# A selective scan: output tiles turned behind the loop, the skip term through TensorE, and a rebuilt front

## What was changed

The output tiles of all batches are turned after the last scan, through four banks, and added to x and stored there. The skip term is added in the accumulator banks by four products per batch with a diagonal matrix of D, at steps 40 to 43 of a batch. The ring of scaled tiles has six places instead of four. In the front the taps read the projection straight from PSUM, the first of them on ScalarE; the bias of the dt product is a row of it; the product is made twice, once for the abs and once for the relu; and VectorE takes over the sums and products that GpSimd had. The batches' projections are interleaved with what follows them.

```diff
-    ZS = 4
-    YZ_AT, OUT_AT, X1_AT = 7, 8, 13
+    ZS = 6
+    YZ_AT, SKIP_AT = 7, 40
+    DK = DR + 1
...
-        x_pad = sb("x_pad", [P, ET, TAPS - 1 + L])
         delta = sb("delta", [P, B, ET, L])
         du = sb("du", [P, B, ET, L])
+        u = sb("u", [P, B, ET, L])
         sz = sb("sz", [P, B, ET, L])
-        dusz = sb("dusz", [P, B, ET, L])
         b_ring = sb("b_ring", [P, 2, ROWS, L])
...
-        u = du
         xs = drive
+        sp_w = drive
         sp_l = state
-        sp_r = b_ring
-        ctxs = zc[:].rearrange("p (r c) l -> p r c l", r=2)
-        ones_off = zc
-        u_d = x_pad[:].rearrange("p e l -> p (e l)")[:, 0:ET * L].rearrange("p (e l) -> p e l", e=ET)
+        ctxs = zc[:, 0:2 * CT].rearrange("p (r c) l -> p r c l", r=2)
...
+        out_bank = decay + turned
...
-            for b in range(B):
-                skip_of(b)
-                sum_of(b)
-                if b:
-                    du_of(b - 1)
-            du_of(B - 1)
-            pool.wait_ge(du_done, 2 * B)
...
+                if n == 0:
+                    pool.wait_ge(du_done, b + 1)
+                if g < 2:
+                    pool.wait_ge(lost_done, B - 1 + g)
...
-            def pad_of(b, e):
+            def tap_of(b, e):
                 act.wait_ge(inproj_done, ET * b + e + 1)
-                if b:
-                    act.wait_ge(tap_added, TAPS * (ET * (b - 1) + e + 1))
-                nc.scalar.activation(x_pad[:, e, TAPS - 1:], acc[e][:], ACT.Copy).then_inc(x_pad_done, 1)
+                nc.scalar.activation(u[:, b, e, :], acc[e][:], ACT.Copy, scale=cols[:, 1 + TAPS, e:e + 1]).then_inc(tap_begun, 1)
...
+            def abs_of(b):
...
+                    nc.scalar.activation(delta[:, b, e, :], decay[e % 2][:], ACT.Abs).then_inc(abs_done, 1)
...
+                    act.wait_ge(lost_done, b - 1)
+                nc.scalar.activation(sp_w[:, b % 2], delta[:, b], ACT.Copy, bias=1.0).then_inc(w_done, 1)
+                if b >= 2:
+                    act.wait_ge(delta_done, b - 1)
+                nc.scalar.activation(sp_l[:, b % 2], delta[:, b], ACT.Ln, bias=1.0).then_inc(ln_done, 1)
...
+            for b in range(B):
                 for e in range(ET):
-                    if b < B:
-                        pad_of(b, e)
-                    if b:
-                        u_of(b - 1, e)
+                    tap_of(b, e)
+                    if e:
+                        u_of(b, e - 1)
+                    elif b:
+                        u_of(b - 1, ET - 1)
                 if b:
+                    proj_of(b - 1)
                     sz_of(b - 1)
-            proj_of(0)
-            u_d_of(0)
+                    c_of(b - 1)
+                    abs_of(b - 1)
+            u_of(B - 1, ET - 1)
+            proj_of(B - 1)
+            sz_of(B - 1)
+            c_of(B - 1)
+            for b in range(B - 1):
+                exp_of(b)
+            abs_of(B - 1)
+            exp_of(B - 1)
             for b in range(B):
-                if b + 1 < B:
-                    proj_of(b + 1)
-                relu_of(b)
-                c_of(b)
-                if b:
-                    ln_of(b - 1)
-                exp_of(b)
-                if b + 1 < B:
-                    u_d_of(b + 1)
-            ln_of(B - 1)
-            act.wait_ge(delta_done, B)
-            act.wait_ge(c_done, B)
+                ln_of(b)
...
+            def taps_of(b, e):
+                dve.wait_ge(tap_begun, ET * b + e + 1)
+                for k in range(1, TAPS):
+                    if k > 1:
+                        dve.wait_ge(tap_added, (TAPS - 1) * (ET * b + e) + k - 1)
+                    nc.vector.scalar_tensor_tensor(u[:, b, e, k:], acc[e][:, 0:L - k], cols[:, 1 + TAPS - k, e:e + 1], u[:, b, e, k:],
+                                                   ALU.mult, ALU.add).then_inc(tap_added, 1)
+
             def stats_of(b):
...
+                dve.wait_ge(w_done, b + 1)
+                dve.wait_ge(ln_done, b + 1)
+                nc.vector.scalar_tensor_tensor(delta[:, b], sp_w[:, b % 2], 1.0, delta[:, b], ALU.subtract, ALU.subtract)\
+                    .then_inc(lost_done, 1)
+                for e in range(ET):
+                    dve.wait_ge(dt_again, ET * b + e + 1)
+                    nc.vector.scalar_tensor_tensor(sp_l[:, b % 2, e, :], acc[e][:], 0.0, sp_l[:, b % 2, e, :], ALU.max, ALU.add)\
+                        .then_inc(sum_done, 1)
+                dve.wait_ge(lost_done, b + 1)
+                dve.wait_ge(sum_done, ET * (b + 1))
+                nc.vector.tensor_tensor(delta[:, b], sp_l[:, b % 2], delta[:, b], ALU.subtract).then_inc(delta_done, 1)
+                dve.wait_ge(delta_done, b + 1)
+                nc.vector.tensor_tensor(du[:, b], delta[:, b], u[:, b], ALU.mult).then_inc(du_done, 1)
...
             def x1_of(b, i):
-                if i == 0:
-                    dve.wait_ge(x_again, 16 * (b + 1))
+                if b == 0 and i == 0:
+                    dve.wait_ge(x_again[0], 16 * (B - 1))
+                if b == B - 1 and i == 0:
+                    dve.wait_ge(x_again[1], 16)
                 dve.wait_ge(out_done, LT * b + i + 1)
-                nc.vector.scalar_tensor_tensor(delta[:, b, i, :], turned[place["out", LT * b + i] % 2][:], tanh_g[:, 0:1], delta[:, b, i, :],
+                nc.vector.scalar_tensor_tensor(delta[:, b, i, :], out_bank[(LT * b + i) % 4][:], tanh_g[:, 0:1], delta[:, b, i, :],
                                                ALU.mult, ALU.add).then_inc(x1_done, 1)
...
             for b in range(B):
-                stats_of(b)
                 for e in range(ET):
                     taps_of(b, e)
-            dve.wait_ge(tanh_done, 1)
-            dve.wait_ge(inproj_done, ET * B)
+                stats_of(b)
+            dve.wait_ge(u_done, ET * B)
             for b in range(B):
                 delta_of(b)
+            dve.wait_ge(tanh_done, 1)
             for k in range(B * TILES):
                 scan_of(k)
                 b, local = divmod(k, TILES)
                 if b and local == YZ_AT:
                     yz_of(b - 1)
-                if b and local >= X1_AT and (local - X1_AT) % 2 == 0 and (local - X1_AT) // 2 < LT:
-                    x1_of(b - 1, (local - X1_AT) // 2)
             yz_of(B - 1)
-            for i in range(LT):
-                x1_of(B - 1, i)
+            for b in range(B):
+                for i in range(LT):
+                    x1_of(b, i)
...
+
+            def dt_of(bank, b, e):
+                return nc.tensor.matmul(bank[:], w_dt[:, e * P:(e + 1) * P], proj[0:DK, b, :], start=True, stop=True)
...
+                    if ET * b + e >= 2:
+                        pe.wait_ge(abs_done, ET * b + e - 1)
+                    dt_of(decay[e % 2], b, e).then_inc(dt_done, 1)
...
+            def skip(b, e):
+                nc.tensor.matmul(acc[e][:], d_diag[:, e, :], u[:, b, e, :], start=False, stop=False, skip_group_check=True)
+
             def out_turn(b, i):
+                at = LT * b + i
                 if i == 0:
                     pe.wait_ge(yz_done, ET * (b + 1))
-                    pe.wait_ge(dusz_done, 2 * (b + 1))
-                dst = ring_bank(("out", LT * b + i))
+                if at >= 4:
+                    pe.wait_ge(x1_done, at - 3)
                 for e in range(ET):
-                    nc.tensor.matmul(dst[:, e * P:(e + 1) * P], sz[:, b, e, i * P:(i + 1) * P], ident[:], is_transpose=True,
-                                     start=(e == 0), stop=False, skip_group_check=True)
-                    mm = nc.tensor.matmul(dst[:, e * P:(e + 1) * P], dusz[:, b, e, i * P:(i + 1) * P], ident[:], is_transpose=True,
-                                          start=False, stop=(e == ET - 1), skip_group_check=True)
+                    mm = nc.tensor.transpose(out_bank[at % 4][:, e * P:(e + 1) * P], sz[:, b, e, i * P:(i + 1) * P], ident[:])
                 mm.then_inc(out_done, 1)
 
-            pe.wait_ge(proj_done, B)
-            pe.wait_ge(relu_done, 2 * ET * B)
+            pe.wait_ge(w_in_in, 16)
+            inproj_of(0)
+            pe.wait_ge(consts, 16 * CONSTS)
+            for b in range(B):
+                if b + 1 < B:
+                    inproj_of(b + 1)
+                xproj_of(b)
+                turn_proj(b)
+            pe.wait_ge(tap_added, (TAPS - 1) * ET * B)
+            for b in range(B):
+                for e in range(ET):
+                    if b:
+                        pe.wait_ge(sum_done, ET * (b - 1) + e + 1)
+                    dt_of(acc[e], b, e).then_inc(dt_again, 1)
+            pe.wait_ge(a_done, 2 + ET)
+            pe.wait_ge(c_done, B)
+            pe.wait_ge(sum_done, ET * B)
             turn(0)
             turn(1)
             for j in range(B * TILES):
@@ -543,10 +501,11 @@
                     turn(j + 2)
                 add(j)
                 b, local = divmod(j, TILES)
```

(95 more changed lines are left out.)

62 lines of the change are left out of this document (21 added, 41 removed).

## The computation

```python
x = jnp.einsum('ed,bld->bel', in_proj_w, hidden_states)     # hidden_states = ctx_1024
xc = jax.lax.conv_general_dilated(xp, conv_w[:, None, :], ...)   # 4 causal taps per channel
u = jax.nn.silu(xc + conv_b[None, :, None])
x_dbl = jnp.einsum('ke,bel->bkl', x_proj_w, u)              # 16 dt rows, 16 B rows, 16 C rows
delta = jax.nn.softplus(jnp.einsum('er,brl->bel', dt_proj_w, dt_lo) + dt_proj_b[None, :, None])
A = -jnp.exp(A_log)
def step(state, xs):
    dA = jnp.exp(d_t[..., None] * A)
    state = state * dA + (d_t * u_t)[..., None] * B_t[:, None, :]
    y_t = jnp.einsum('ben,bn->be', state, C_t)
y = y + D[None, :, None] * u
y = y * jax.nn.silu(z)                                      # z = layernorm(x)
x = x + jnp.tanh(g_xattn[0]) * y
```

## Where the time went without the edit

| what | value |
|---|---|
| time, median of 3 runs (range) | 1558.78 us (1557.79 to 1562.18) |
| profiled execution | 1555.39 us, span 1553.6 us |
| VectorE scans, L430, x256 | 296.8 us busy |
| GpSimd drive tiles, L263, x128 | 299.1 us busy, 2369 ns each |
| ScalarE decay and scaled tiles, L329 and L336 | 199.2 and 196.5 us busy |
| busy tenths of DVE, slices 1 to 16 of 40 | 6733599589597686 |
| granted TensorE clock, slices 1 to 16 | 9765599799798897 |
| DMA, GB/s: the first 40 us, and the fastest slice | 151 and 243 |

### Profiler output for the unedited kernel

How to read it: one execution, slowest core, us unless ns; L and a number is a source line. 1 busy time by engine, 2 the same in 40 slices (tenths; PEclk the granted TensorE clock), 3 DMA queues, 4 the chain that set the end, 5 groups by cost and what they waited for, 6 DMA issues and landing times. The chain is left out here.

```text
span 1553.6 us, 20021 instructions
## 1 busy us (share of the span) xinstructions
PE 1252.1 (81%) x7106; PEld 736.9 (47%) x7107; DVE 877.1 (56%) x1246; ACT 647.6 (42%) x1109; POOL 603.4 (39%) x366
## 2 busy tenths in 40 slices
PE   6571099688697784997789847999999999999998
PEld 2120077566576672443666623344445444544443
DVE  6733599589597686663465545655454335343222
ACT  4576199589496683253344333241112012101000
POOL 1136999588496652755787221000100010000000
PEclk9765599799798897898899968999999999999999
DMA  4000112022121107657556454221210030000000
GB/s 156 30 2 0 54 55 82 27 82 82 26 84 55 55 32 243 210 122 172 167 183 190 143 187 136 81 65 34 83 63 1 0 97 26 1 1 28 0 0 28
DMA packets 50590, 119.75 MB, mean 77 GB/s; under 512 B 8158, under 2 KB 9388, under 8 KB 48336
## 3 DMA queue, kind: packets, MB, share of 16 engines
q1 hardware_dynamic: 41504, 91.70, 18.1%
q0 software_dynamic: 9008, 27.02, 6.3%
HBM read 87.30 MB, written 31.40 MB: 76 GB/s over the span
## 5 line engine op out<-in xcount | busy, mean ns | idle before, releaser
L263 POOL TENSOR_TENSOR s_drive<-s_du,s_b_ring 128x1024 f32<-128x1024 f32 x128 | 299.1, 2369 | 79.6 <-DVE s_state L430 78.2
L430 DVE TENSOR_TENSOR_SCAN s_state<-scan_decay,s_drive 128x512 f32<-128x512 f32 x256 | 296.8, 1212 | 26.7 <-PE scan_turned L512 13.3
L512 PE MATMUL scan_turned<-s_ident,s_state 128*128 128x128 f32 x1024 | 178.7, 301 | 133.4 <-DVE s_state L430 71.8
L329 ACT ACTIVATE scan_decay<-s_delta,s_a_neg 128x512 f32<-128x512 f32 x256 | 199.2, 778 | 91.1 <-DVE s_state L430 70.0
L512 PEld LDWEIGHTS scan_turned<-s_ident,s_state 128*128 128x128 f32 x1024 | 121.5, 151 | 183.1 <-ACT s_zc L336 91.6
L336 ACT ACTIVATE s_zc<-scan_turned,s_c_col 128x512 f32<-128x512 f32 x256 | 196.5, 769 | 17.2 <-PE scan_turned L512 17.2
L1814 PE MATMUL ffn_g<-f_xt,f_wg 128*128 128x512 f16 x768 | 177.6, 381 | 12.3 <-DVE f_hid L1689 10.9
L1823 PE MATMUL ffn_out<-f_wo,f_h 128*128 128x512 f16 x768 | 175.6, 379 | 1.4 <-DVE f_wo L1619 1.4
L521 PE MATMUL scan_acc<-s_ident,s_zc 128*128 128x128 f32 x1024 | 167.6, 290 | 11.0 <-DVE s_sz L415 11.0
L1814 PE MATMUL ffn_u<-f_xt,f_wl 128*128 128x512 f16 x768 | 176.2, 379 | 0.0
L1689 DVE SCALAR_TENSOR_TENSOR f_hid<-ffn_u,f_sg 128x512 f32<-128x512 f32 x64 | 44.2, 691 | 226.8 <-PE ffn_u L1814 226.8
(11 more groups left out here) (202 smaller groups left out, 1628.7 us busy)
## 6 DMA issues: line engine op xcount, KB each, us to landing
s_b_ring<-b_rows_scratch SPq DMA_DIRECT2D x16, 1024.0 KB, 4.8
expert_out_scratch<-m_xs SPq DMA_DIRECT2D x39, 256.0 KB
m_raw_up<-w_up SPq DMA_DIRECT2D x10, 512.0 KB, 7.0
m_raw_dn<-w_down SPq DMA_DIRECT2D x10, 512.0 KB, 7.7
s_drive<-x SPq DMA_DIRECT2D x4, 1024.0 KB, 6.8
s_delta<-x SPq DMA_DIRECT2D x4, 1024.0 KB, 5.1
m_xs<-x_scratch SPq DMA_DIRECT2D x4, 1024.0 KB, 12.0
m_mix<-w_out POOLq DMA_DIRECT2D x8, 512.0 KB, 7.4
```

The costliest lines, as they stand in the source:

```text
L263: nc.gpsimd.tensor_tensor(drive[:, g % 2, e:e + 2, :], du[:, b, e:e + 2, :], b_ring[:, chunk % 2, row, :].unsqueeze(1).broadcast_to([P, 2, ...
L329: nc.scalar.activation(decay[k % 2][:], delta[:, b, e, :], ACT.Exp, scale=a_neg[:, e, n:n + 1]).then_inc(decay_done, 1)
L430: nc.vector.tensor_tensor_scan(state[:, g % 2, e, :], decay[k % 2][:], drive[:, g % 2, e, :], 0.0, ALU.mult, ALU.add)\
L512: mm = nc.tensor.transpose(dst[:, e * P:(e + 1) * P], state[:, g % 2, e, i * P:(i + 1) * P], ident[:])
```

## Measured

Faster: a run takes 5.8% less time than it did.

The kernel after takes 1469.26 us (median of 4 runs, 1466.23 to 1472.54), the kernel before 1558.28 us (4 runs, 1557.06 to 1562.18). The ratio is 0.9425, with a 95% interval of 0.9396 to 0.9454: 89.0 us less by the medians. The two profiled executions have spans of 1553.6 and 1470.7 us, 82.9 us apart.

A forecast was written before the change was run, and what follows sets the result against it. VectorE was taken to set the pace in the scan loop, at 1.18 us a scan. Batch changes 63 plus front 36, less tail 18 and diagonal products 3, gave 78 us gained, so 1481 us, range 1460 to 1508.

The forecast's parts named there:

- The batch changes: Scan loop, three inner batch changes: VectorE no longer awaits four output tiles at each; 21 us each, 63 us in all gained.
- The diagonal products: Scan loop, TensorE: 16 products for the skip term, nearly cancelled by the deeper ring, counted as 3 us lost.
- the deeper ring of scaled tiles: Scan loop: expected to nearly cancel TensorE's 16 diagonal products, leaving 3 us of loss.
- The front: Before the first scan: rebuilt without GpSimd in the softplus, scans begin at about 152 us instead of 188.68; 36 us gained.
- the stretch ahead of VectorE's part: In the front: taps, projections and the exponentials before VectorE's softplus work, done at about 103 us.
- the softplus of the four batches: End of the front, on VectorE: 13 us at most per batch, 44 to 53 us for four.
- The tail: After the last scan: twelve more tiles, 9 us, and 3 MB more stores, partly overlapped; counted as 18 us lost.
- The stores: In the tail: 3 MB more stored, 13 to 20 us at 151 to 243 GB/s, partly overlapped with the tiles.
- The route to a slower kernel: Scan loop: TensorE stays at 1.2 GHz, 143 us over 256 tiles, kernel ends at 1624 us; slower given chance 0.03.

## Looking back

### Why the prediction was right, and which steps missed

**The main cause.** Most of the 89.0 us come from the batch changes in the scan's loop, where VectorE waited for output tiles in a round trip through ScalarE and TensorE, 7.8 us for two scans that take 2.3: the tile stood in VectorE's order ahead of a scan on which, by way of ScalarE and TensorE, the next tile depended. Moving the tiles behind the loop, alone, took the kernel from 1555.6 to 1497.0 us, and its loop from 383.1 to 315.9 us. The rest comes from the front, where GpSimd and VectorE handed the softplus back and forth: the skip term taken from GpSimd and ScalarE brought the first scan from 185.8 to 163.8 us, and the sums and products given to VectorE brought it to 149.4 us; with the three together the kernel took 1470.9 us, the kernel after 1469.3 us.

**The batch changes, each a batch's gating product and the 16 scans behind it: right in place and size, the reason only in part.** The prediction gave 21 us for each of three. In the kernel after they take 24.1, 23.9 and 23.7 us, where they took 45.4, 45.3 and 46.3. With the tiles behind the loop alone the loop gained 67.2 us, 22.4 for each. It named two things as the cause, that VectorE takes the tiles in its order and that they share two banks with the scan. The sharing does not make the waits by itself: with the banks still shared and VectorE's place for the tiles moved by two scans, one number in the code, the kernel took 1496.9 us, as with the tiles moved out. Nor do the extra transposes: with half of the output transposes left out the three batch changes shrank by only 8.3 of 137.0 us. What the sharing adds to a round while VectorE's place stays as before is open; the code's order and the rows make it about 1.7 of 7.8 us, an estimate that no run tested.

**The diagonal products: too cheap.** The prediction gave them 3 us and let the deeper ring of scaled tiles nearly cancel them. They cost 7 us: with them the loop took 323.0 us instead of 315.9, and without them, in the kernel after, 316.9 instead of 324.3. TensorE needs 0.88 us for a tile's turn and add at full clock and has 0.3 us to spare at VectorE's pace of 1.18; a product of 0.86 us does not fit. The ring of six gave nothing visible: with four the loop of otherwise the same work took 323.0 us, with six 324.3.

**The front: 36 us predicted, 38.4 in the traces.** The first scan was put at 152 us and came at 150.3. The parts were less exact and cancelled: the stretch ahead of VectorE's part ended at 108.7 us, not 103, and the softplus of the four batches then took 41.6 us, not 44 to 53, since an operation over 2,048 columns is 2.29 us when GpSimd is idle; the 3.43 us that it took from the trace before was measured beside a busy GpSimd. About 3 of the 38.4 us are no gain of the change: in three kernels with the front of before unchanged the scans began at 185.6 to 185.8 us, not at 188.7. That the sum of this term came out is partly luck. Of the rebuilding only GpSimd's share mattered: with taps, dt product and order of before and GpSimd out of the softplus, scans began at 149.4 us.

**The tail: the term that was mis-sized.** It was given 18 us and grew by 8.1. The 16 tiles take 0.66 us each on VectorE, 10.5 us together. The stores were to take 13 to 20 us more, at 151 to 243 GB/s; that was what the core had moved on average in slices of 38.8 us, a demand and not a limit. The DMA line of the kernel after in the window 470 to 510 us, 40 slices of 1 us, shows the stores of 4 MB from 485 on at near 380 GB/s, most of them while VectorE still worked:

```profile
GB/s 0 0 0 0 102 215 412 336 0 0 0 0 0 0 0 135 379 383 373 383 362 381 389 391 379 385 254 0 37 102 397 377 370 226 205 164 146 193 377 418
```

From VectorE's last output tile to the next block's first work it took 8.2 us before and 10.6 after, only 2.4 more. This term is 10 us of the 12 us by which the prediction, 1481 us, lay over the measured 1469.26; the other misses, 4 us too little for the batch changes, 2 too little for the front and 4 too little for the products, nearly cancelled by luck.

**The route to a slower kernel did not come.** The price of a TensorE held at 1.2 GHz through the loop was 143 us. The granted clock in the loop was 0.95 instead of 0.90. Before, it was 0.78 from 283 to 314 us, where TensorE stood idle for over 3 us in each round, and 1.00 from 320 to 376 us, where the scans followed each other. In the round trip the four transposes of a tile took 1.06 us, in the undisturbed loop 0.60.

**What the sum leaves.** The traces' parts give 38.4 + 58.9 - 8.1 - 6.2 = 83.0 us, the spans' difference; the medians differ by 89.0, since the profiled execution of the kernel before was 2.9 us under its median and that of the kernel after 3.3 us over. The 6.2 us are in blocks that the change does not touch, where single executions of eight kernels lay between 961 and 972 us; their cause is open.

### What to carry to other kernels

When engines that work in order pass tiles round, ask of each operation not only how long it takes but what stands behind it in its engine's order, and whether the thing it waits for needs that. A wait of 4.8 us that returned with every tile was gone when the waiting operation was put two scans later: such a place is one number, and is to be tried before work is moved or rebuilt. Before an engine off the path is given a bit more work, compare its time for one item with the pace of the one that sets it (0.88 us against 1.18 leaves no room for 0.86), and take the speed of a transfer from a stretch where it runs alone, not from an average over a long slice of the profile.

### What the runs showed of the hardware beyond that

GpSimd and VectorE take turns when both read two tensors from SBUF. The kernel before shows it in the timeline of the two:

```profile
96.89 6.70 POOL L236 TENSOR_TENSOR s_b_ring<-s_b_ring,s_state 128x1024 f32<-128x1024 f32 x2 [17.45 <-ACT s_state L323]
97.95 3.44 DVE L407 TENSOR_TENSOR s_delta<-s_delta,s_zc 128x2048 f32<-128x2048 f32 x1 [10.67 <-ACT s_state L323]
```

Alone, two such operations of GpSimd take 4.64 us and the one of VectorE 2.29. Here the one of VectorE ends at 101.39 instead of 100.24, and GpSimd's two need 6.70 us, 2.06 more. That is close to turns taken whole, GpSimd 2.3, VectorE 2.3, GpSimd 2.3. The Trainium skill (SBUF — State Buffer, Who interferes with whom) states that a VectorE instruction with two SBUF inputs contends with a GpSimd instruction that reads SBUF, and that whoever comes first holds the ports for its whole instruction; by that rule, these rows agree. In the loop, where the scan has its decay from PSUM and its drive from SBUF, there is no such loss: a scan takes 1.18 us beside the drive tiles and 1.17 while GpSimd is idle (two in 2.33 us at 288.98), a drive tile 2.37 on average and 2.36 while VectorE is idle (at 291.45).

The first microseconds scatter: VectorE's first statistics waited for the first load of x until 13.4 us in the profiled execution of the kernel before, and until 11.2 to 11.3 us in the three kernels whose front is the same. The later blocks scatter too: 961.2 us before, 967.5 after, 962.8 with the tiles moved out, 966.9 with the skip term on TensorE as well, 971.5 with VectorE's sums too, and 961.4 to 963.8 in the other three, in code that is the same in all. Single executions of a kernel differed by up to 10 us. What makes the later blocks scatter is open.
